# Scores one slot ahead and a ring of four probability buffers in a sparse-attention decoder layer

## The diff under test

TensorE makes the scores of the next pair of heads in the slot before (both heads for qt < 2, the first head for qt >= 2), behind the transposes of the probabilities; the second head's scores for qt >= 2 are made at the head of the own slot. ScalarE copies the first head's (or both heads') scores out at the slot's head and the second head's behind the exponentials. The exponentials are written to one of four probability buffers in place of the score buffer, GpSimd multiplies them by the mask in place, and TensorE transposes from the ring. A score buffer is free once its exponentials are made; a probability buffer is free once the head four before has been transposed.

```diff
--- before.py
+++ after.py
@@ -152,7 +152,7 @@
         found = sb("found", [P, 2, 8])
         fetched = sb("fetched", [P, 2, 2])
         wanted = sb("wanted", [P, 2])
-        prob = [sb(f"prob{k}", [P, T]) for k in range(2)]
+        prob = [sb(f"prob{k}", [P, T]) for k in range(4)]
         prob_t_all = sb("prob_t", [P, 2, QT, P])
         prob_t = [prob_t_all[:, k, :, :] for k in range(2)]
 
@@ -481,9 +481,8 @@
                 n = 2 * (8 * (QT * b + qt) + p) + k
                 pool.wait_ge(exp_done, val(n + 1))
                 pool.wait_ge(keep_ready, val(n + 1))
-                wait(pool, prob_turned, n - 1)
-                nc.gpsimd.tensor_tensor(prob[k][:, 0:W], S[(2 * p + k) % 8][:, 0:W], keep[k][:, 0:W],
-                                        ALU.mult).then_inc(prob_ready, 1)
+                E = prob[(2 * p + k) % 4][:, 0:W]
+                nc.gpsimd.tensor_tensor(E, E, keep[k][:, 0:W], ALU.mult).then_inc(prob_ready, 1)
 
             def root(stat, signal, n, k):
 
@@ -638,7 +637,7 @@
                 h, n = 2 * p + k, 2 * (8 * (QT * b + qt) + p) + k
                 two = 2 * W <= T
                 act.wait_ge(s_made, val(n + 1 + two))
-                wait(act, prob_ready, n - 7 + two)
+                wait(act, exp_done, n - 7 + two)
                 if two:
                     nc.scalar.activation(S_all[:, h % 8:h % 8 + 2, 0:W],
                                          psS.rearrange("p (k n) -> p k n", k=2)[:, :, 0:W], ACT.Copy
@@ -701,7 +700,8 @@
                 W = (qt + 1) * P
                 h, n = 2 * p + k, 2 * (8 * (QT * b + qt) + p) + k
                 act.wait_ge(over_ready, val(n + 1))
-                nc.scalar.activation(S[h % 8][:, 0:W], S[h % 8][:, 0:W], ACT.Exp,
+                wait(act, prob_turned, n - 3)
+                nc.scalar.activation(prob[h % 4][:, 0:W], S[h % 8][:, 0:W], ACT.Exp,
                                      bias=neg_m[:, p % 4, k:k + 1]).then_inc(exp_done, 1)
 
             def turned_out(b, qt, p, k):
@@ -746,7 +746,7 @@
 
             def attention(kind, b, qt, p):
                 if kind == "scores":
-                    return [(2, lambda: scores_out(b, qt, p, 0)), *([] if qt < 2 else [(4, lambda: scores_out(b, qt, p, 1))]),
+                    return [(0.2, lambda: scores_out(b, qt, p, 0)), *([] if qt < 2 else [(1.9, lambda: scores_out(b, qt, p, 1))]),
                             (5.3, lambda: counts(b, qt, p)), (5.5, lambda: shutting(b, qt, p))]
                 if kind == "classify":
                     return [(5.4, lambda: sides(b, qt, p))]
@@ -851,14 +851,14 @@
                                  ).then_inc(s_made, 1)
 
             def turn_probs(b, qt, p, k):
-                n = 2 * (8 * (QT * b + qt) + p) + k
+                h, n = 2 * p + k, 2 * (8 * (QT * b + qt) + p) + k
                 two = 2 * (qt + 1) * P <= T
                 pe.wait_ge(prob_ready, val(n + 1))
                 wait(pe, probt_ready, n - k if two else n)
                 col = k * 256 if two else 0
                 for j in range(qt + 1):
                     mm = nc.tensor.transpose(psP[:, col + j * P:col + (j + 1) * P],
-                                             prob[k][:, j * P:(j + 1) * P], ident[:, :])
+                                             prob[h % 4][:, j * P:(j + 1) * P], ident[:, :])
                 mm.then_inc(prob_turned, 1)
 
             def values(b, qt, p, k):
@@ -943,7 +943,12 @@
 
             def attention(kind, b, qt, p):
                 if kind == "scores":
-                    return [(1, lambda: scores(b, qt, p, 0)), (1.1 if qt < 2 else 3, lambda: scores(b, qt, p, 1))]
+                    own = [(0, 0), (1, 0)] if qt == 0 and p == 0 else [(1, qt)] if qt >= 2 else []
+                    pieces = [(1, lambda k=k: scores(b, qt, p, k)) for k, _ in own]
+                    q = (qt, p + 1) if p < SLOTS - 1 else (qt + 1, 0)
+                    if q[0] < QT:
+                        pieces += [(3.2, lambda k=k: scores(b, *q, k)) for k in range(2 if q[0] < 2 else 1)]
+                    return pieces
                 if kind == "out":
                     return [(1.2, lambda: turn_probs(b, qt, p, 0)), (1.25 if qt < 2 else 3.1, lambda: turn_probs(b, qt, p, 1)),
                             (7, lambda: values(b, qt, p, 0)), (7.1, lambda: values(b, qt, p, 1))]
```

## What the kernel has to compute

```python
q = _sparsify_last_dim_topk(proj(wq), feature_keep)
k = _sparsify_last_dim_topk(proj(wk), feature_keep)
v = _sparsify_last_dim_topk(proj(wv), feature_keep)
scores = jnp.einsum('bhqd,bhkd->bhqk', q, k) / math.sqrt(HEAD_DIM)
scores = jnp.where(causal[None, None], neg_inf, scores)
topk_vals, topk_idx = jax.lax.top_k(scores, k_keep)          # k_keep = 64
sparse_scores = _scatter_last(jnp.full_like(scores, neg_inf), topk_idx, topk_vals)
attn = jax.nn.softmax(sparse_scores, axis=-1)
out = jnp.einsum('bhqk,bhkd->bhqd', attn, v)
...
x = _layernorm(x + self_attention(x))
x = _layernorm(x + cross_attention(x, ctx_1024))
x = _layernorm(x + experts(x))
```

## The kernel as it stood

| | |
|---|---|
| median of 3 runs | 1846.59 us (1846.26 to 1852.48) |
| profiled execution, its own time | 1836.56 us |
| span of the profile | 1834.8 us |
| VectorE (DVE) busy | 1457.9 us, 79% |
| TensorE (PE) busy | 1209.2 us, 66% |
| ScalarE (ACT) busy | 1068.6 us, 58% |
| GpSimd (POOL) busy | 781.5 us, 43% |

### Profiler output for the unedited kernel

The page is one execution under the profiler, slowest core; times in us unless marked ns, Lnnn a source line. Parts: engine busy times, 40 slices in busy tenths (PEclk is TensorE's granted clock), DMA queues, the critical chain, the costliest instruction groups (busy, mean ns, idle before and its releaser), DMA issues. The chain is left out here.

```text
span 1834.8 us, 30330 instructions
## 1 busy us (share of the span) xinstructions
PE 1209.2 (66%) x5451; PEld 905.5 (49%) x5451; DVE 1457.9 (79%) x3780; ACT 1068.6 (58%) x2906; POOL 781.5 (43%) x1364
## 2 busy tenths in 40 slices
PE   3444347886867687867537687967477778665386
PEld 2222135664646475645426465645355656353364
DVE  4998868789998768789898778899887687899911
ACT  1111166787746677678537676686456776766221
POOL 3344345554435365434225545343353645432232
PEclk7766656696756687768658686667566877776587
DMA  6000000000000000000000000000000000000000
GB/s 189 12 9 11 9 1 4 13 7 12 1 18 1 18 2 19 7 13 1 9 12 8 13 8 13 8 12 1 8 12 11 10 19 4 16 1 4 12 3 15
DMA packets 21900, 25.00 MB, mean 14 GB/s; under 512 B 3881, under 2 KB 19266, under 8 KB 21698
## 3 DMA queue, kind: packets, MB, share of 16 engines
q1 hardware_dynamic: 13840, 16.45, 2.7%
q10 hardware_dynamic: 7858, 6.46, 1.2%
HBM read 20.73 MB, written 2.17 MB: 12 GB/s over the span
## 5 line engine op out<-in xcount | busy, mean ns | idle before, releaser
L849 PE MATMUL psSF<-k_t,q_h 128*128 (+4 forms) x512 | 278.0, 650 | 112.4 <-ACT S_all L647 69.0
L485 POOL TENSOR_TENSOR prob<-S_all,keep 128x128 f32<-128x128 f32 (+3 forms) x256 | 219.4, 876 | 260.0 <-DVE keep L1157 253.1
L860 PE MATMUL psPU<-ident,prob 128*128 128x128 f32 x640 | 158.0, 376 | 216.3 <-POOL prob L485 202.4
L860 PEld LDWEIGHTS psPU<-ident,prob 128*128 128x128 f32 x640 | 98.4, 191 | 300.5 <-issue 196.3
L683 ACT ACTIVATE over<-S_all,thresh 128x128 bf16<-128x128 f32 (+3 forms) x256 | 141.8, 560 | 134.1 <-POOL thresh L512 102.1
L1143 DVE TENSOR_TENSOR_SCAN count<-mark 128x128 f32<-128x128 bf16 (+3 forms) x256 | 211.3, 866 | 0.2
L928 PE MATMUL psPU<-x_in,w 128*128 128x128 f32 x1024 | 187.4, 359 | 30.0 <-POOL x_in L527 29.7
L928 PEld LDWEIGHTS psPU<-x_in,w 128*128 128x128 f32 x1024 | 181.2, 272 | 43.4 <-POOL x_in L527 27.9
L870 PEld LDWEIGHTS psO<-v_s,prob_t 128*128 128x128 f32 x1280 | 196.2, 232 | 12.6 <-ACT prob_t L715 6.7
L870 PE MATMUL psO<-v_s,prob_t 128*128 (+1 forms) x1280 | 191.5, 288 | 4.3 <-ACT prob_t L715 4.3
L849 PEld LDWEIGHTS psSF<-k_t,q_h 128*128 128x128 f32 x512 | 112.1, 268 | 143.9 <-issue 133.0
(11 more groups left out here) (179 smaller groups left out, 2760.0 us busy)
## 6 DMA issues: line engine op xcount, KB each, us to landing
gate_b<-gate_rows SPq DMA_DIRECT2D x16, 512.0 KB, 3.6
w<-in_w ACTq DMA_DIRECT2D x2, 2048.0 KB
prob_t<-in_x_t SPq DMA_DIRECT2D x16, 128.0 KB, 2.1
x_rows<-in_x SPq DMA_DIRECT2D x16, 128.0 KB, 2.1
out<-fin SPq DMA_DIRECT2D x16, 128.0 KB
S_all<-in_w_qkv SPq DMA_DIRECT2D x1, 768.0 KB, 5.9
gate_b<-in_ctx_t ACTq DMA_DIRECT2D x4, 128.0 KB
head_rows<-in_head_rows SPq DMA_DIRECT2D x1, 512.0 KB
```

What stands on the lines that cost most here:

```text
L485: nc.gpsimd.tensor_tensor(prob[k][:, 0:W], S[(2 * p + k) % 8][:, 0:W], keep[k][:, 0:W], ALU.mult).then_inc(prob_ready, 1)
L849: nc.tensor.matmul(out, q_h[h % 4][:, :], k_t[:, h // 8, ds(b * T, W)], start=True, stop=False)
L860: mm = nc.tensor.transpose(psP[:, col + j * P:col + (j + 1) * P], prob[k][:, j * P:(j + 1) * P], ident[:, :])
```

## Forecast, written ahead of the run

VectorE, busy 79% of the span, was taken to bound the kernel in the attention stretch. 27 us off its waits less 10 us lost in narrow tiles gave 17 us, from 1846.6 to 1830 us, between 1802 and 1853.

## On the chip

New time over old: 0.995, so faster.

Seven runs of the changed kernel have a median of 1836.56 us (1835.65 to 1840.50), seven of the kernel before on the same chip 1846.59 us (1842.28 to 1852.48): the ratio is 0.995, interval 0.9932 to 0.9967, so the change gains about 10 us. The profiled execution of the kernel before (1836.56 us) was quicker than any of these seven, and that of the changed kernel (1835.65 us) the quickest of its seven; so the two traces show where waits went, but not the 10 us as a difference of their spans (1834.8 and 1833.9 us).

A forecast was written before the change was run, and what follows sets the result against it.

The forecast's parts named there:

- 27 us were to go: VectorE's waits in the attention stretch: 27 us saved if every one of the 39 fell by 0.7 us.
- 0.7 us: Chain from mask through transposes and copies to signs, 384 or 512 columns: 0.89 us freed less a hand-off of about 0.2.
- VectorE's 39 waits on the others: VectorE's waits for TensorE or ScalarE in the attention stretch, 86.0 us in all, where a cut there would count.
- the hand-off: Between the probabilities' first copy out and the second transposes: about 0.2 us, taken off the 0.89 us freed.
- the 86.0 us: VectorE's waits: softmax maximum 27.0, first normalisation's sum 21.3, head denominators 18.4, slot's first operation 19.3.
- The four waits of VectorE: Softmax's maximum, first normalisation's sum, head denominators, and the slot's first operation wanting ScalarE's signs and counts: 86.0 us.
- The narrow tiles were to lose 10 us: With 128 or 256 columns, both heads' scores stand ahead of the projections' work on TensorE: about 10 us taken back.
- The 0.65 us a head: TensorE's time for one head's scores in tiles of 128 or 256 columns, by the mean of all widths.
- GpSimd's mask in place was to cost the same: Mask on GpSimd: masking in place costs the same work, and the change adds no arithmetic.
- ScalarE's waits for its score copies were to turn mostly into a longer wait for the threshold: ScalarE: idle time before its score copies goes, but most becomes a longer wait for the threshold, which VectorE sets.
- The strongest way to a slower kernel: Narrow tiles: 1.3 us exposed in about 2 of 7 projection slots, 21 us and more lost, about 1862 us; slower 0.16.
- the 17 us: Whole kernel: net saving forecast, 27 less 10 us, from 1846.6 to 1830 us; faster with 0.6.

## Afterwards

### Why the prediction was right in its time, and wrong in most of its reasons

The main cause: in the tiles of 128 and 256 columns the scores of the next pair now run one slot ahead, and ScalarE copies them out at the slot's head; on top of the ring of four probability buffers this takes 23 us off, more than the 18 us or so that the ring by itself costs. With the ring alone the kernel took 1859.62 us, against 1841.62 for the kernel before on the same chip (ratio 1.0086, 1.0054 to 1.0119). With the ring and the early scores in these narrow tiles alone it took 1836.18 us, 0.9961 of the time before (0.9941 to 0.9981), which is the full change's 0.995 within the intervals. No other part does it: the ring with early scores in the wide tiles alone (384 and 512 columns) took 1.0072 of the time before (1.0046 to 1.0098), no better than the ring alone within the intervals, and the early scores without the ring 1.0142 (1.0122 to 1.0162). Where in the kernel the 10 us went is not shown: the profiled execution of the kernel before was a quick one, and by width of tile the two traces differ by 3.3 us at most in the last three of the four batches (narrow tiles 464.7 us before and 462.2 after, 384 columns 279.7 and 276.4).

- *27 us were to go, 0.7 us for each of VectorE's 39 waits on the others, since the second head's scores no longer stand between the two transposes of probabilities.* This step failed. The 0.7 us is real: in the slot of 512 columns looked at, the second copy of probabilities ended 3.52 us behind the mask before and 2.74 us after (the hand-off, put at about 0.2 us, took 0.05). But that order exists in the wide tiles alone, and the waits are elsewhere: split by tile, 44.9 of the 86.0 us lie in tiles of 128 and 256 columns, 41.0 in those of 384, and none in those of 512, which took 435.7 us before and 435.6 after in those three batches. In the 384 column tiles the scores moved out of a time in which TensorE would wait for ScalarE's copy anyway, to a place ahead of the projections' transposes: there TensorE's wait for that copy rose from nothing to 39.0 us (from 13.9 to 81.5 over all tiles), and ScalarE's waits for the projections' transposes from nothing to 15.4 us (from 25.9 to 75.4 over all tiles). The four waits of VectorE fell by 9.7 us in all, not by 27, and 4.4 of that in the 384 columns; two other waits of VectorE rose by 9. With the scores put behind the projections' matmuls the 384 column tiles fell from 276.4 to 267.2 us and ScalarE's waits there from 15.4 to 2.3, which shows what that place costs there.
- *The narrow tiles were to lose 10 us, since their scores come behind the transposes and ahead of the projections.* Wrong in sign, and the error that matters most; the 10 us were a figure without a working. (The 0.65 us a head was a misread row that came out right by luck: 650 ns is the mean of one of a head's two matmul instructions over all widths, and both heads of 256 columns took 1.28 us.) Early scores in the narrow tiles took the kernel with the ring from 1859.62 to 1836.18 us. A slot with projections in such a tile is not always bound by VectorE: in the fifth slot of one tile of 256 columns (slots are counted by VectorE, from the end of one selection to the next) TensorE was busy 13.29 of 16.00 us, ScalarE 13.03 and VectorE 9.01. What TensorE waits for there is ScalarE's copy of the transposed rows, and ScalarE reaches it sooner when the score copy no longer stands between its exponentials and that copy: 4.17 us after the start of its compare before, and 3.72 with the ring and early scores in narrow tiles. The early scores stand ahead of the rows' transposes, but TensorE still waits for ScalarE behind them, so they are not exposed here. TensorE in that slot (start, duration, idle before; the cross-attention's queries, then sixteen matmul instructions of the experts) before, and with the ring and early scores in narrow tiles:

```profile
670.98 1.85 PE L891 MATMUL psB<-x_t,w_q 128*128 128x128 f32 x8 [2.71 <-ACT x_t L725]
672.62 2.93 PE L928 MATMUL psPU<-x_in,w 128*128 128x128 f32 x16
```

```profile
670.40 1.16 PE L891 MATMUL psB<-x_t,w_q 128*128 128x128 f32 x8 [2.32 <-ACT x_t L725]
671.39 1.95 PE L928 MATMUL psPU<-x_in,w 128*128 128x128 f32 x16
```

The wait fell from 2.71 to 2.32 us, and the matmuls behind it ran in 1.16 us in place of 1.85, and in 1.95 in place of 2.93, at the upper clock level. The whole slot (stretch, length, busy time of PE, PEld, DVE, ACT and POOL, granted clock, DMA share, GB/s) before, then with the ring and early scores in narrow tiles, then in the changed kernel:

```profile
666.33:682.33 16.00, 13.29 (x74) 11.19 (x74) 9.01 (x20) 13.03 (x33) 8.75 (x16) 0.89 0.01 2
```

```profile
665.51:680.12 14.61, 12.11 (x75) 9.74 (x75) 8.19 (x19) 13.06 (x34) 8.98 (x16) 1.00 0.00 1
```

```profile
669.03:684.58 15.55, 13.05 (x82) 10.63 (x81) 8.20 (x19) 13.99 (x37) 8.99 (x16) 1.00 0.00 1
```

This slot shows how it can work and is not the sum: in the changed kernel the fourth slot of these tiles grew by about what the fifth and the seventh lost, and the 256 columns took 209.1 us against 209.0 before.

- *GpSimd's mask in place was to cost the same, and the ring was priced at nothing.* Wrong. One mask takes 903 ns in place of 876 (226.4 us of 256 against 219.4), and the ring by itself made the kernel 18 us slower. Most of that goes with TensorE's granted clock. In the fourth slot of one tile of 256 columns, with the ring alone, TensorE waited 3.88 us for ScalarE's copy of the heads, and the sixteen matmul instructions of the experts behind it took 3.52 us, against 1.95 us behind a wait of 0.93 us in the kernel before. The granted clock of that slot was 0.83, against 1.00 before. ScalarE then waited 3.19 us for these matmuls before its GELUs (1.57 before), and VectorE 2.29 us for the compare behind these in the fifth slot (0.51 before). The fifth slots of all narrow tiles of the three later batches took 93.2 us together, against 81.0 before. Twelve unused matmuls (their result is never read) in two such waits of TensorE brought them to 77.5 us, and the ring alone from 1.0086 to 1.0021 (1.0002 to 1.0039) of the time before, about 13 of the 18 us; that kernel did more work than the ring alone and was faster. The Trainium skill, page "TensorE: Matmul & The Clock Gate", Part 1, says of TensorE's clock that "the default state is throttled, and activity releases the throttle". The traces agree: the fifth slot of that tile stands at 0.90 with the ring alone and at 1.00 with the unused matmuls, 17.55 us against 14.60. In the kernel before it stood at 0.89 as well and took 16.00 us; there it did not start late.
- *The clock is not the whole gain.* The same unused matmuls brought the kernel before nothing (1.0011, 0.9992 to 1.0030) and the changed kernel nothing that the runs resolve (0.9972, 0.9950 to 0.9994, where it had 0.995 without them). With them in all three, the ring alone (1845.63 us) comes within 0.2% of the kernel before (1842.54), and the changed kernel (1837.26) is 0.3 to 0.4% below the kernel before and 0.5% below the ring alone. That part goes with the new order: in the narrow tiles the score copy, 0.57 us with 256 columns, leaves the stretch between ScalarE's exponentials and its copies for the projections, and is made at the slot's head, where ScalarE would wait for the threshold (102.1 + 31.4 us of such waits over all tiles before, 79.5 + 20.1 after). That this copy is all of it was not shown: in every run the scores' place on TensorE and their copy's place on ScalarE moved together in the narrow tiles, or the scores' place went behind the projections.
- *ScalarE's waits for its score copies were to turn mostly into a longer wait for the threshold.* Wrong: ScalarE's idle time before its score copies fell from 175.9 to 51.6 us, but the wait for the threshold fell too, as just said. What rose are the waits for TensorE's transposes of probabilities, 41.8 to 124.3 us for the wide tiles' copies alone.
- *The strongest way to a slower kernel was to be the narrow tiles' scores, exposed ahead of the projections.* It did not come. The slower way that exists is the order without the ring: ScalarE then stood 212.5 us at the slot's head for GpSimd's mask, where its score copies had waited 37.6 us for it before, and the kernel took 1.0142 of the time before (1867.94 us).

So the time, 1836.56 us against 1830 forecast, came out near by luck, with 10 of the 17 us: a gain of 27 us that hardly came from where it was sought, a loss of 10 us that was a gain of 23 over the ring alone, and a cost of 18 us for the ring that was put at nothing, nearly cancelled. What stays open: why removing ScalarE's wait for the mask, with the order unchanged, moves TensorE's waits to where they cost the clock. With the ring alone the third slots of the 256 column tiles took 5.5 us less in three batches and the fourth and fifth 10.5 more; the traces show the longer wait and the lower clock behind it, not where the wait comes from.

### What to carry to other kernels

A piece of work that stands between two others on an in-order engine may be filling a wait: before moving it, read what the engine would do in its place, and what stands behind the new place. Price such a move by kind of tile; here the same move gained in the narrow tiles, did nothing in those of 512 columns, where none of VectorE's four waits lay, and the place that was best for one width (behind the projections) was the worst for another. And take the parts of a change singly: two parts that each lost 0.9% and 1.4% gained 0.5% together, since one frees the buffer that the other needs.

### What the runs showed of the hardware that was not expected

TensorE got faster by being given more to do: with twelve unused matmuls in a wait of 2.7 to 3.9 us, a slot in which it was busy 14.84 of 17.55 us at a granted clock of 0.90 became one of 14.60 us at 1.00. The clock also goes with the scatter of one and the same kernel, though which of the two follows the other is not shown: of eight executions of the ring alone the three with the lowest mean granted clock (0.686 to 0.690) took 1863 to 1866 us, and the one with the highest (0.700) 1850 us. Of 29 executions of the kernel before on one chip, the ten with the lowest clock (0.692 to 0.699) had a median of 1845.4 us, and the ten with the highest (0.701 to 0.705) 1838.0. The changed kernel stood at 0.700 to 0.709. The clock does not order different kernels: with the early scores but without the ring it was 0.701 to 0.705, at 1867.94 us. GpSimd's multiply of a float32 tile by a bfloat16 mask took 27 ns longer, of 876, when it wrote over its input (902 to 904 ns in the eight kernels with the ring, 876 to 877 in the three without); whether the same buffer or the other address does it was not tried.
